# Sixteen-head attention: the next batch's row transposes one slot earlier, their modulation split over two slots, their normalisation two slots earlier

## What was changed

The transposes of the next batch's rows move on TensorE from slot 10 (`LN_SLOT`) to slot 9 (`LAST_OWN`), ahead of that slot's projection. `ln_modulate` takes the column chunks it is to do: chunk 0 runs at the end of ScalarE's slot 9, once that slot's projection has been computed, and chunk 1 in slot 10 between the reading of the transposed probabilities and the exponentials, where before both ran behind the exponentials of slot 10. The normalisation moves on VectorE from slot 8 to slot 6. The subtraction (`ln_rest`) stays in slot 10.

```diff
-        def ln_modulate(act, p, b, j, hi):
+        def ln_modulate(act, p, b, j, hi, parts=range(DC)):
...
-            for c in range(DC):
+            for c in parts:
                 for dst in (nf[j][:, c * SEQ:(c + 1) * SEQ], hi[c]):
                     last = act.activation(dst, T[:, c * SEQ:(c + 1) * SEQ], ACT.Identity,
                                           scale=mod[:, p, 0, c, bass.ds(b, 1)],
                                           bias=mod[:, p, 1, c, bass.ds(b, 1)])
-            last.then_inc(ln_nf, 1)
+            if DC - 1 in parts:
+                last.then_inc(ln_nf, 1)
...
                 prob_transpose(pe, now[0], prob[i % 2], i % 2, 0)
-                if i == LN_SLOT and not last:
+                if i == LAST_OWN and not last:
 
                     pe.wait_ge(proj_lo, item(b, LAST_OWN))
                     ln_transpose(pe, A, b + 1, 0)
...
                 pt_read(act, now[0], i % 2, 0)
+                if i == LN_SLOT and not last:
+                    ln_modulate(act, A, b + 1, 0, aT_hi, [1])
                 if ahead:
                     score_exp(act, ahead[0], SB_[i % 2], i % 2, prob[i % 2], 1.0)
-                if i == LN_SLOT and not last:
+                if i == LAST_OWN and not last:
 
                     act.wait_ge(proj_mm, item(b, LAST_OWN) + 1)
-                    ln_modulate(act, A, b + 1, 0, aT_hi)
+                    ln_modulate(act, A, b + 1, 0, aT_hi, [0])
...
                 mh_projected("vector", dve, b, i, first, last)
-                if i == 8 and not last:
+                if i == 6 and not last:
                     ln_norm(dve, A, b + 1, 0)
                 pt_rest(dve, now[0], i % 2, 0)
```

## The program it belongs to

```python
def _attention(x, W_qkv, W_out, b_out):
    qkv = x @ W_qkv                                   # 256 -> 3 x 1024
    q, k, v = jnp.split(qkv, 3, axis=-1)              # 16 heads of 64
    attn = jax.nn.softmax(einsum('bqhd,bkhd->bhqk', q, k) * DH ** -0.5, axis=-1)
    out = einsum('bhqk,bkhd->bqhd', attn, v).reshape(Bq, Tq, INNER)
    return out @ W_out + b_out

x = x + g_msa * _attention(_modulate(_layernorm(x), sh_msa, sc_msa), W_qkv, W_out, b_out)
```

## Where the time went without the edit

| what | before |
|---|---|
| median of three runs | 1899.54 us |
| time of the profiled execution | 1899.73 us |
| span of the profiled execution | 1897.6 us |
| TensorE matmul busy | 1754.8 us (92%) |
| VectorE busy | 1355.4 us (71%) |
| ScalarE busy | 1146.9 us (60%) |
| GpSimd busy | 873.6 us (46%) |
| mean granted TensorE clock, share of full speed | 0.966 |
| TensorE's share of the chain that ended last | 77% |

### Profiler output for the unedited kernel

The page is one execution under the profiler, slowest core; times in us unless marked ns, Lnnn a source line. Parts: engine busy times, 40 slices in busy tenths (PEclk is TensorE's granted clock), DMA queues, the critical chain, the costliest instruction groups (busy, mean ns, idle before and its releaser), DMA issues.

```text
span 1897.6 us, 36653 instructions
## 1 busy us (share of the span) xinstructions
PE 1754.8 (92%) x12739; PEld 1587.3 (84%) x12739; DVE 1355.4 (71%) x3357; ACT 1146.9 (60%) x2858; POOL 873.6 (46%) x949
## 2 busy tenths in 40 slices
PE   5888979999999999999999979999888989989998
PEld 3657878888889888888889979999777978879997
DVE  5878866676777767677677665555999969985663
ACT  3445646666666666666666655556655746656664
POOL 1535645655665555656565533332444523331111
PEclk7999989999999999999999989999999989989999
DMA  8222200000000000000000001110111112220111
GB/s 288 64 56 70 87 20 4 10 10 10 10 10 10 9 8 10 4 10 10 10 10 10 7 15 31 29 30 27 47 43 50 52 25 44 46 58 23 45 45 45
DMA packets 110969, 65.87 MB, mean 35 GB/s; under 512 B 81530, under 2 KB 92788, under 8 KB 110788
## 3 DMA queue, kind: packets, MB, share of 16 engines
q1 hardware_dynamic: 110788, 63.54, 12.3%
HBM read 59.06 MB, written 4.46 MB: 33 GB/s over the span
## 4 chain that ended last, share of the span: by engine, by line
PE 77%; DVE 10%; issue 6%; ACT 5%; POOL 1%; DMA 1%; DVEq 0%; POOLq 0%; SPq 0%; ACTq 0%
PE bank L255 21%; PE bank L257 20%; PE bank L256 20%; PE bank L1036 7%; PE bank L985 6%; PE bank L379 2%; DVE xn L342 2%; DVE hl L577 1%; PE bank L438 1%; ACT nf L392 1%; DVE nTlo L399 1%; DVE aTlo L399 1%; ACT nThi L392 1%; ACT prob L1008 1%; DVE upd L608 1%
## 5 line engine op out<-in xcount | busy, mean ns | idle before, releaser
L1023 POOL TENSOR_SCALAR prob<-prob,rinv 128x256 f32<-128x256 f32 x512 | 467.3, 925 | 343.0 <-DVE rinv L1017 342.1
L571 ACT ACTIVATE hf<-bank,vecs 128x512 f32<-128x512 f32 x240 | 168.0, 700 | 302.4 <-PE bank L257 302.4
L577 DVE TENSOR_TENSOR hl<-hf,hh 128x512 fp32r<-128x512 f32 x240 | 196.7, 820 | 157.4 <-ACT hh L571 157.0
L1045 ACT ACTIVATE pthi<-bank 128x512 fp32r<-128x512 f32 x272 | 164.6, 605 | 196.5 <-PE bank L1036 193.9
L1008 ACT ACTIVATE prob<-bank,nmax 128x256 f32<-128x256 f32 x544 | 253.8, 479 | 39.6 <-DVE nmax L1281 21.1
L998 DVE TENSOR_REDUCE nmax<-bank 128x2 f32<-128x512 f32 x256 | 175.6, 686 | 142.1 <-PE bank L985 141.8
L334 POOL TENSOR_TENSOR rstd<-vareps,mhalf 128x2 f32<-128x2 f32 x128 | 106.1, 829 | 343.9 <-DVE vareps L330 343.2
L257 PE MATMUL bank<-WBhi,hh 128*128 128x256 f32 x768 | 217.7, 284 | 0.0
L256 PE MATMUL bank<-WBlo,hh 128*128 128x256 f32 x768 | 217.6, 283 | 0.0
L255 PE MATMUL bank<-WBhi,hl 128*128 128x256 f32 x768 | 217.3, 283 | 0.0
L255 PE MATMUL bank<-aThi,WAlo 128*128 128x256 f32 x576 | 177.4, 308 | 41.1 <-DVE aTlo L399 31.7
(11 more groups left out here) (164 smaller groups left out, 5310.6 us busy)
## 6 DMA issues: line engine op xcount, KB each, us to landing
gates<-gate_scratch SPq DMA_DIRECT2D x96, 256.0 KB, 3.7
agate<-gate_scratch SPq DMA_DIRECT2D x32, 256.0 KB, 3.2
stage<-in_L_cond_W SPq DMA_DIRECT2D x64, 64.0 KB, 2.3
out<-x SPq DMA_DIRECT2D x16, 256.0 KB, 2.2
adaw<-in_L_cond_Wc SPq DMA_DIRECT2D x1, 3072.0 KB, 17.9
stage<-in_L_cond_W_qkv SPq DMA_DIRECT2D x8, 384.0 KB, 3.5
x<-in_x SPq DMA_DIRECT2D x1, 2560.0 KB, 16.8
stage<-in_L_cond_ff_w SPq DMA_DIRECT2D x32, 64.0 KB, 2.1
```

The lines of the kernel that those rows point to most:

```text
L571: last = act.activation(dst[:, :], U_BANKS[c % 2][:, :], ACTF[p], bias=vecs[:, at:at + 1])
L577: dve.tensor_tensor(hl[r][:, :], hf[r][:, :], hh[r][:, :].bitcast(F32), ALU.subtract).then_inc(h_lo, 1)
L1023: last = pool.tensor_scalar(dst[:, q, :], dst[:, q, :], rinv[i][:, q:q + 1], None, ALU.mult)
L1045: act.activation(pt[i][0][:, :], PTB[i][:, :], ACT.Copy).then_inc(pt_hi, 1)
```

## Measured

Change in run time: -1.8%.

The changed kernel takes 1867.85 us, median of four runs (1864.21 to 1869.04), against 1899.88 us for the kernel before, measured beside it (1896.93 to 1901.83). The ratio is 0.9824 with a 95% interval of 0.9805 to 0.9843: 32 us less, faster than the forecast 1874.5 us and outside its range of 1871 to 1885 us, on the fast side. The profiled execution has a span of 1865.3 us, against 1897.6.

What follows compares the result with a forecast made beforehand. TensorE bounds the sixteen-head stage, back to back except for its wait for the next batch's rows. 15 batches x 1.8 us = 27 us at most, less about 2 us for slips: 1899.5 - 25 = 1874.5 us, range 1871 to 1885.

Steps and rivals of the forecast that it cites:

- TensorE's wait for the rows: Sixteen-head stage, 300 to 1090 us: TensorE's one recurring wait, for `aTlo`, 27.7 us over 15 times; shortening it shortens the kernel.
- the low half of the rows would come 1.8 us earlier: Slots 9 and 10, ScalarE: modulation passes end about 617.86 instead of 619.68 us, 1.8 us earlier, nearly the whole wait.
- the moved transposes are even: TensorE, slots 9 and 10: the transposes moved to slot 9 cost the same there as they save in slot 10.
- the term of 27 us for the wait: TensorE's wait for `aTlo`, once per batch: 15 batches x 1.8 us = 27 us gained at most.
- the 2 us taken off for small slips: Deduction from the 27 us sum for small slips, about 2 us, leaving a gain of 25 us.
- the sum puts the clock at nothing: Whole-kernel sum: 1899.5 - 25 = 1874.5 us, from the wait and slips only; nothing is removed from TensorE's work.
- the later exponentials are a risk with about 0.2 us to spare: ScalarE, slot 10: head 12's exponentials about 0.9 us later; slack before slot 12's scores falls from 0.67 to 0.2 us.
- the normalisation in the earlier slot costs nothing: VectorE, slot 6: the normalisation keeps its duration there and its inputs are ready.

## Looking back

### Why the prediction was right in its mechanism and too low in its gain

**The main cause.** The kernel got 32 us faster because ScalarE modulates the next batch's rows before slot 10's exponentials, half of it already in slot 9. That cut TensorE's wait per batch from 1.85 to 0.46 us (20 us over 15 batches). And with it the TensorE clock stopped falling to 1.2 GHz behind the wait: over the sixteen-head stretch, from 270 us on, the same matmuls are busy 785.67 instead of 798.27 us, 12.6 us less.

**That TensorE's wait for the rows is what counts: right.** The forecast read the wait for the low half of the next batch's rows, 27.7 us in the stretch from 300 to 1090 us, as the only recurring one there and said that what shortens it shortens the kernel. With nothing changed but the order on ScalarE, the modulation ahead of slot 10's exponentials, the wait fell to 14.1 us and the kernel took 1876.07 us against 1901.28.

**That the low half of the rows would come 1.8 us earlier: right.** Counted from the reading of slot 10's transposed probabilities, the projection that needs it starts 1.82 us earlier.

**That the moved transposes are even, costing in slot 9 what they save in slot 10: wrong for the wait.** They are even for TensorE's work, but the modulation starts from slot 10's probability transposes, and the row transposes used to stand behind those. Moved ahead of them, they no longer fill part of the wait. With the transposes and the normalisation moved and the modulation left alone, the wait grew from 1.85 to 2.29 us and the kernel took 1909.94 us against 1901.28. So the term of 27 us for the wait (15 batches x 1.8 us) should have been 15 x (1.82 - 0.44) = 20.7 us; the 2 us taken off for small slips hid only part of that.

**The step that failed: the sum puts the clock at nothing.** The forecast, 1874.5 us with a range of 1871 to 1885, counted only the waiting time and took TensorE's work as unchanged in length; its lower end is about the whole wait of 27.7 us gone, with no room for more. The trace of before already held the other part: a granted clock of 0.98 over the stretch, and 0.50 for some 3 us behind 8 of the 15 waits, starting 0.6 to 1.6 us after the matmuls had resumed. With the wait left as long as it was, but filled with transposes that nothing reads, the clock stayed at 1.00 and the kernel took 1890.43 us against 1901.28, though nothing was ready sooner. The 12.6 us of this term outweigh the 6.6 us by which the wait's gain was set too high; the two errors partly cancel, and that is luck. The shorter wait alone would have given about 1879.5 us (1899.88 - 20.4), inside the range; the clock carried the result out of it on the fast side. The Trainium skill says in "TensorE: Matmul & The Clock Gate", section "Loop structure matters more than you think", that the loop nest decides whether matmuls stay at the high clock. The trace agrees: with a wait of 1.85 us in each turn of the loop over the batches the granted clock of the stretch was 0.98, and with one of 0.46 us it was 1.00.

**That the later exponentials are a risk with about 0.2 us to spare: right.** 0.34 us is left between the end of head 13's exponentials and the scores, 0.67 before, and no wait appeared. Even with all four modulation passes ahead of slot 10's exponentials none appeared.

**That the normalisation in the earlier slot costs nothing: right, and it also brings nothing.** With the normalisation alone put back into slot 8, the changed kernel took 1868.13 us, against 1867.85.

### What to carry to other kernels

When TensorE waits once per turn of a loop, read the granted clock in the stretch right behind the wait, not only its mean: matmuls of the same shape that take 0.42 us there and 0.28 us elsewhere are part of the wait's price, here 12.6 us beside 20. On an engine that feeds the bottleneck, put the work that the bottleneck waits for ahead of the work that is needed later; here swapping two steps gave 25 of 32 us. When work is moved out of a wait of the bottleneck engine, ask whether it was filling that wait: moved alone, it can make the wait longer by its own length.

### What the runs showed of the hardware that was not expected

On an otherwise busy TensorE the clock fell to 1.2 GHz behind 8 of 15 equal waits of 1.85 us, behind 11 of 15 of 2.29 us, and behind none of 15 of 0.94 us or of 0.46 us. The fall did not come in the wait but 0.6 to 1.6 us into the work after it, and each cost about 1.6 us (12.6 us over 8). The waits and the work behind them are alike, yet the distance from the end of the wait to the fall was 1.6, 1.3, 1.1, 0.8 and 0.6 us for the first five falls, two batches apart, and then 1.4, 1.1 and 0.9. So the moment of the fall is not set by the wait alone; what sets it, and why the clock fell behind some of the equal waits and not behind others, stays open. Matmuls whose result nothing reads kept the clock up and made the kernel faster by 10.9 us.
